# Relation layers: TensorE sums a slot's tiles by neighbouring block in PSUM, and VectorE adds them with one operation

## The diff under test

PE's side of a slot in the relation layers is now `sum_near`: it loads eight offsets into registers (from `tile_at`, a table that DVE computes once, behind the first graph layer), waits for DVE's add of the slot two before (`sum_added`, which replaces `tile_added` there), writes zeros over the slot's two banks with two matmuls, waits for the one-hots, and adds each product at its offset. DVE's side is `add_near`: one register load and one operation of 768 columns in place of eight of 96. The first block of each slot (`slot_at`) is a copy kept from the first layer's table. The branch for a set flag keeps `sum_edges`.

```diff
+        slot_at = sloc[0:1, 0:GROUPS].bitcast(I32)
+        tile_at = src_col[0:1, :].bitcast(I32)
...
+        near_bank = [psum[:, 2 * i * BANK:2 * (i + 1) * BANK] for i in range(2)]
+        near_sums = [a.rearrange("p (i w) -> p i w", w=P)[:, :, 0:D] for a in near_bank]
...
+            def sum_near(g, n, t0):
+                at = values_of(pe, tile_at, t0, GT, 0, (GT - 1) * P)
+                pe.wait_ge(sum_added, n + 1)
+                pe.sem_inc(begun, 1)
+                for i in range(2):
+                    nc.tensor.matmul(near_sums[g % 2][:, 4 * i:4 * i + 4, :], no_row[:, :],
+                                     col_no[:, 0:4 * D].rearrange("p (i w) -> p i w", i=4), start=True, stop=True)
+                pe.wait_ge(onehot_ready, GROUPS + n + 1)
+                pe.sem_inc(begun, 1)
+                for j in range(GT):
+                    nc.tensor.matmul(near_bank[g % 2][:, bass.ds(at[j], D)], onehot[:, g % 2, j * P:(j + 1) * P],
+                                     rows[:, g, j, 0:D], start=False, stop=True, skip_group_check=True).then_inc(rows_free, 1)
+
+            def near_round(l, it, also=None):
+                r = l * ROUNDS + it
+                for g in range(SLOTS):
+                    pe.wait_ge(gathered[g], (ROUNDS + r + 1) * (16 * GT))
+                    sum_near(g, r * SLOTS + g, (it * SLOTS + g) * GT)
+                    if also is not None:
+                        also(g)
...
                 with pe.Fori(0, ROWS_A) as row:
-                    sum_round(ROUNDS + row, lambda g: turn(row, g))
+                    near_round(0, row, lambda g: turn(row, g))
...
+            then(V.tensor_copy(slot_at, slot_base))
...
+                def add_near(it, g):
+                    n = (it + l * ROUNDS) * SLOTS + g
+                    b = values_of(dve, slot_at, it * SLOTS + g, 1, 0, NB - GT)[0]
+                    dve.wait_ge(rows_free, n * GT + ((GROUPS + 1 + SLOTS) * GT))
+                    dve.wait_ge(sum_added, n + 2)
+                    a = acc[:, bass.ds(b * D, GT * D)].rearrange("p (i w) -> p i w", w=D)
+                    V.tensor_tensor(a, a, near_sums[g % 2], ALU.add).then_inc(sum_added, 1)
...
+            at_slot = tile_at.rearrange("a (s j) -> a s j", j=GT)
+            then(V.tensor_tensor(at_slot, tiles_dst[0:1, PADT:PADT + T].rearrange("a (s j) -> a s j", j=GT),
+                                 slot_at.unsqueeze(2).broadcast_to([1, GROUPS, GT]), ALU.subtract))
+            then(V.tensor_scalar(tile_at, tile_at, float(P), None, ALU.mult))
```

More of the change, by code:

```diff
@@ L1400, in sum_slot, with sum_round @@
                                      start=True, stop=True).then_inc(rows_free, 1)
-            def sum_round(r, also=None):
+            def sum_near(g, n, t0):
[17 more added lines that the diff above has]
+                        also(g)
+            def sum_round(r):
                 for g in range(SLOTS):
@@ L1405, in sum_round @@
                     sum_slot(g, r * SLOTS + g)
-                    if also is not None:
-                        also(g)
             def sum_edges(first):
@@ L1505, in _ @@
                 with pe.Fori(0, ROWS_A) as row:
-                    sum_round(ROUNDS + row, lambda g: turn(row, g))
+                    near_round(0, row, lambda g: turn(row, g))
                 transform(1)
                 with pe.Fori(0, NB - ROWS_A) as i:
-                    sum_round(2 * ROUNDS + i, lambda g: turn(i + ROWS_A, g))
+                    near_round(1, i, lambda g: turn(i + ROWS_A, g))
                 with pe.Fori(0, 2 * ROUNDS - NB) as i:
-                    sum_round(2 * ROUNDS + NB - ROWS_A + i)
+                    near_round(1, NB - ROWS_A + i)
                 pe.wait_ge(operand_made, 4)
@@ L1965, in sum_edges, with sum_near, slot_onehot @@
                 add_slot(ROUNDS - 1, SLOTS - 1)
+            def sum_near(l, places_of):
+                def slot_onehot(it, g):
+                    make_onehot(g, (it + (1 + l) * ROUNDS) * SLOTS + g, places_of(it * (SLOTS * GT) + g * GT))
+                def add_near(it, g):
[5 more added lines that the diff above has]
+                    V.tensor_tensor(a, a, near_sums[g % 2], ALU.add).then_inc(sum_added, 1)
+                slot_onehot(0, 0)
+                for g in range(1, SLOTS):
+                    slot_onehot(0, g)
+                    add_near(0, g - 1)
+                with dve.Fori(0, ROUNDS - 1) as i:
+                    for g in range(SLOTS):
+                        slot_onehot(i + 1, g)
+                        if g:
+                            add_near(i + 1, g - 1)
+                        else:
+                            add_near(i, SLOTS - 1)
+                add_near(ROUNDS - 1, SLOTS - 1)
+                dve.wait_ge(sum_added, (l + 1) * GROUPS + 2)
             V.tensor_tensor(blocks(h), blocks(h), acc_and_n[:, :].rearrange("p (b w) -> p b w", w=RS)[:, :, 0:D],
@@ L2037, in silu_and_norm, with relation_layer @@
                     dve.sem_inc(hT_in, 1)
-            def relation_layer(l, first):
+            def relation_layer(l, first=None):
                 then(V.memset(acc[:, :], 0.0))
@@ L2049, in relation_layer @@
                 projected(2 + l, tab, None, bias2[:, l, :])
-                sum_edges(first, lambda t: loc_dst[:, bass.ds(t, GT)])
+                if first is None:
+                    sum_near(l, lambda t: loc_dst[:, bass.ds(t, GT)])
+                else:
+                    sum_edges(first, lambda t: loc_dst[:, bass.ds(t, GT)])
                 for lo, hi in PARTS:
@@ L2148, in _ @@
                 silu_and_norm()
+                dve.sem_inc(sum_added, 1)
                 for l in range(2):
-                    relation_layer(l, (1 + l) * ROUNDS)
+                    relation_layer(l)
                 dve.wait_ge(rows_counted, NB + 1)
```

## The computation

```
for l in range(L):                                   # L = 2
    xb = h.reshape(N, B, S)                          # B = 8 blocks of S = 12 features
    transformed = jnp.einsum('nbi,rbio->rnbo', xb, weights[l]).reshape(R, N, D)   # R = 8 relations
    msg = transformed[etype, src] * edge_norm
    agg = jax.ops.segment_sum(msg, dst, num_segments=N)
    h_new = agg + h @ loop_w[l] + bias[l]
    h = jax.nn.relu(h_new) if l < L - 1 else h_new
```

## Baseline

| what | us |
|---|---|
| median of 3 executions without the profiler | 7451.0 (7447.78 to 7455.83) |
| the profiled execution: its span, first to last instruction | 8461.5 |
| first graph layer's pass over the edges, of the profiled span | about 1555 to 3135 |
| first relation layer, slots | about 3800 to 5045 |
| second relation layer, slots | about 5153 to 6411 |
| dense steps at the end | about 6460 to 8460 |

### Its profile

How to read it: one execution, slowest core, us unless ns; L and a number is a source line. 1 busy time by engine, 2 the same in 40 slices (tenths; PEclk the granted TensorE clock), 3 DMA queues, 4 the chain that set the end, 5 groups by cost and what they waited for, 6 DMA issues and landing times.

```text
span 8461.5 us, 137122 instructions
## 1 busy us (share of the span) xinstructions
PE 5291.4 (63%) x43763; PEld 4245.3 (50%) x43764; DVE 2665.6 (32%) x6088; ACT 1602.0 (19%) x3471; POOL 3312.3 (39%) x3299
## 2 busy tenths in 40 slices
PE   3332332466666668884444445444445999999998
PEld 2111111233333338873333334333335999999998
DVE  5000001577767663232222222222223111111111
ACT  2221121013455641021111112111110000000000
POOL 2555556656555530006666654666661000000000
PEclk7655565578777788895665567666657999999999
DMA  6111111623333335442222243222225666666665
GB/s 256 47 46 42 48 45 47 70 60 79 82 82 90 87 52 179 141 151 63 64 64 62 71 67 120 71 64 71 64 60 127 200 198 198 200 198 198 200 198 164
DMA packets 532598, 914.46 MB, mean 108 GB/s; under 512 B 223705, under 2 KB 366058, under 8 KB 532254
## 3 DMA queue, kind: packets, MB, share of 16 engines
q1 hardware_dynamic: 285816, 621.27, 23.8%
q0 software_dynamic: 104896, 162.89, 9.4%
q10 hardware_dynamic: 141670, 128.06, 4.9%
HBM read 705.38 MB, written 205.67 MB: 108 GB/s over the span
## 4 chain that ended last, share of the span: by engine, by line
PE 48%; another core or an unknown queue 23%; issue 13%; DVE 7%; ACT 4%; DVEq 2%; POOL 1%; ACTq 1%; DMA 1%; POOLq 0%; SPq 0%
PE bank L1454 28%; PE bank L1319 4%; PE bank L1399 3%; PE bank L1308 2%; PE bank L1480 2%; PE bank L1161 2%; PE bank L1472 2%; PE bank L1431 2%; DVEq L1898 1%; ACT staged_records L912 1%; ACT own_term L901 1%; ACT staged_records L1083 1%; POOL rec_dst L771 1%; DVE rows L1867 1%
## 5 line engine op out<-in xcount | busy, mean ns | idle before, releaser
L786 POOL DMA_INDIRECT rows<-relation_table,staged_rows x1664 | 1642.8, 987 | 1652.0 <-DMA staged_rows<-table_rows_of_tiles 808.7
L1454 PE MATMUL bank<-own_term,h_transposed 128*128 128x192 f16 x16464 | 1379.1, 247 | 56.1 <-DMA h_transposed<-edge_counts_T 33.5
L1454 PEld LDWEIGHTS bank<-own_term,h_transposed 128*128 128x128 fp8e4 x16464 | 1365.7, 98 | 57.5 <-issue 56.6
L786 POOL DMA_INDIRECT rows<-node_table,records_in x832 | 880.1, 1058 | 695.8 <-PE bank L1308 408.7
L1454 PE MATMUL bank<-own_term,staged_records 128*128 128x192 f16 x12348 | 1032.4, 246 | 0.0
L1454 PEld LDWEIGHTS bank<-own_term,staged_records 128*128 128x128 fp8e4 x12348 | 1020.0, 98 | 0.0
L771 POOL DMA_INDIRECT rec_dst<-staged_records,staged_record_rows x781 | 771.4, 988 | 622.3 <-ACT staged_record_rows L921 387.0
L1399 PE MATMUL bank<-rows,onehot 128*128 128x96 f32 x3328 | 637.9, 351 | 494.4 <-issue 386.7
L1950 DVE TENSOR_TENSOR edge_sums<-edge_sums,bank 128x96 f32 x1664 | 421.4, 253 | 1542.6 <-PE bank L1399 638.1
L1399 PEld LDWEIGHTS bank<-rows,onehot 128*128 128x128 f32 x3328 | 574.7, 258 | 549.3 <-issue 538.8
L1472 PE MATMUL bank<-ident,staged_records 128*128 128x128 bf16 x2401 | 273.8, 276 | 806.2 <-ACT staged_records L1083 629.9
(11 more groups left out here) (346 smaller groups left out, 5311.7 us busy)
## 6 DMA issues: line engine op xcount, KB each, us to landing
h_transposed<-edge_counts SPq DMA_DIRECT2D x280, 784.0 KB, 4.2
staged_records<-edge_counts SPq DMA_DIRECT2D x210, 784.0 KB, 4.2
h_transposed<-edge_counts_T SPq DMA_DIRECT2D x56, 784.0 KB, 4.3
rec_dst<-records_in SPq DMA_DIRECT2D x80, 520.0 KB, 7.1
records_in<-rec_dst SPq DMA_DIRECT2D x104, 400.0 KB
edge_counts_T<-staged_records ACTq DMA_DIRECT2D x343, 112.0 KB
staged_records<-edge_counts_T ACTq DMA_DIRECT2D x49, 784.0 KB
edge_counts<-staged_records ACTq DMA_DIRECT2D x49, 784.0 KB
```

The costliest lines, as they stand in the source:

```text
L786: pool.indirect_dma_start(out=rows[:, g, j, 0:D], out_offset=None, in_=source, in_offset=at(ap=index(g, j), axis=0)).then_inc(gathered[g], 16)
L1454: last = nc.tensor.matmul(banks[j][:, 0:2 * D], slots[c][:, at:at + P], z[:, c * SB + i, :], start=(c == 0 and i == 0), stop=(c == SG - 1 ...
```

## Timing with the edit

New time over old: 0.9941, so faster.

The changed kernel takes 7409.2 us (median of 4 runs, 7407.5 to 7414.4) where the kernel before takes 7452.1 (7447.8 to 7455.8): a ratio of 0.9941, with a 95% interval of 0.9930 to 0.9953. That is 43 us faster. The prediction had 7451 and no change as the likeliest case; its range, 7380 to 7530, holds the time, though not by its likeliest case.

What follows compares the result with a forecast made beforehand. The prediction took POOL's unbroken chain of gathers to bound the relation layers, with PE and DVE changes hidden behind it. Its terms summed to 0 + 0 + 0.2 = 0.2 us on 7451.0, so 7451 us, range 7380 to 7530.

Steps and rivals of the forecast that it cites:

- no change: Likeliest case: no difference that can be told, under about 15 us; 7451 us, 50 in 100.
- POOL's gathers set the pace, and the waits were the recording's.: Relation layers: POOL's gathers give 10.0 to 10.4 us a slot; its 357 us of waits are a cost of recording.
- The rival of real waits: Faster: PE's and DVE's handshake holds POOL up without the profiler too; 7273 us, at best 7094; 10 in 100.
- DVE's saving is off the path.: Adds in the relation layers: DVE saves 2.07 us a slot, worth nothing on the path, covered by POOL's pace.
- PE gets 2.1 us a slot longer.: PE in the relation layers: register load 1.2 us plus zeros 0.88, bounds 1.5 to 2.9, still below POOL's pace.
- The layers' ends and the tables cost nothing.: After each layer's last gather PE's 2.1 more and DVE's 2.07 less give 0.0 us; the tables add 0.2.
- The loss is 0.34 us a slot now.: Relation layers, kernel before: gathers lengthened by meeting one-hots lose 70 us over 208 slots; could be 0 to about 1.0.
- They start net about 0.3 earlier, within -1.2 and +0.5.: DVE's one-hots per slot: PE's end 2.1 us later, adds and start 2.07 + 0.34 earlier, net about 0.3 earlier.
- Nothing fixes the place.: Held against the one-hots falling worse (19 in 100): nothing fixes where one-hots fall among the gathers 1.25 us apart.
- The faster rival: One-hots fall better among the gathers, the loss going towards 0: at most -70 us, typically -35, 7416 us; 15 in 100.
- the slower one: One-hots fall worse into the gathers: loss up to 1.0 us a slot, up to +137 us, typically +45, 7496; 19 in 100.

Runs made afterwards that it cites:

- e7: The changed kernel with the place numbers that one-hots are compared with in PSUM, not SBUF, and PE waiting for one-hots ahead of its zeros: 7348.2 us.
- e11: The kernel before, with its row of place numbers in PSUM instead of SBUF and nothing of the change: 7356.8 us.
- undisturbed before: The kernel before, unchanged, profiled again without the earlier profile's standstills: span 7451.0 us, measured time 7452.7 us.
- e9: The changed kernel with seven VectorE operations added ahead of each wide add, reading the sums and writing where nobody reads: 7481.3 us.
- e6: The changed kernel with five VectorE operations added ahead of each wide add, reading the sums and writing where nobody reads: 7424.3 us.

## Afterwards

### Why the prediction was wrong

**POOL's gathers set the pace, and the waits were the recording's.** Right. The profile again of the same kernel has a span of 7451.0 where the earlier trace rows came from one of 8461.5; its register operations in the adds all take 0.040 to 0.045 us, none 1.07. The rival of real waits was rightly set apart.

**DVE's saving is off the path.** Right in itself: 223 us less of work, and with nothing held up the layers of e7 and e11 are equally long. What it left out is that an edit off the path can move what holds the path up.

**PE gets 2.1 us a slot longer.** Too much. The term was the register load at 1.2 and the zeros at 0.88. Measured on the changed kernel (duration ns min/median/max):

```profile
L555 PEldq TENSOR_LOAD <-source_column x208: 587/592/609, 3111.2 to 5349.9; - x104
```

The load takes 0.59 and the two matmuls of zeros 0.80 from first to last. From the end of a slot's last gather to its first product it is 3.1 us in a typical slot where it was 1.75, so 1.35 more, and the products themselves take 3.56 for 3.72. PE never became the bound, as said.

**The layers' ends and the tables cost nothing.** Right: from the last gather of the first layer to the first of the second 106.6 us for 106.1, behind the second layer's last gather 2070 for 2070.

**"The loss is 0.34 us a slot now."** This is the first step that failed. The 70 us were read from a profile in which the standstills let PE finish most slots' products 17 to 34 us behind their last gather, where it is 5.4 to 8.5 in undisturbed before, so that the one-hots fell elsewhere among the gathers. Undisturbed they cost 99 us, 0.48 a slot. With the sawtooth as read above, the mean over all places is about 0.44 a slot (an estimate) and not the 0.6 that the prediction held against it: the loss wasn't low, so nothing spoke for "worse" over "better". Alone this wouldn't have changed the forecast, as the next step shows. Durations of single operations could be carried over from the disturbed profile; a loss that hangs on where two engines' operations meet could not.

**"They start net about 0.3 earlier, within -1.2 and +0.5."** The second step that failed, and the one that decides. DVE's part was 2.5 earlier (2.07, and 0.42 of start), nearly as forecast; PE's was 1.2 later, not 2.1. In the first layer the one-hots of two slots in four moved from 9.1 and 9.5 us behind the last gather to 7.8, and those of a third from 9.1 to 6.1 (there PE's products take 2.0); only behind the column sums, where PE comes late, they stayed (12.1 and 12.0). Put into the chain of gathers described above (an estimate), the one-hots of undisturbed before lose 100 us unmoved and 59 when each comes 1.25 us earlier, 41 less (48 were measured). With 0.3 they lose 91, 9 less: "no change", as forecast. So the term for PE, 2.1 for a measured 1.2, stands between the forecast and the 43 us. Most of it is one load, 0.59 for 1.2, whose duration in this place no row of the kernel before showed. But the load put right alone, which makes it 0.9 earlier, would still have given "no change" (1 to 4 us less in the chain): the small terms beside it, the zeros at 0.80 for 0.88 and the products at 3.56 for 3.72, decide as much. Between 0.6 and 1.25 us earlier the chain goes from 26 us more to 41 less, so a sum of durations good to a few tenths of a microsecond can't forecast this loss.

**"Nothing fixes the place."** The third, and the one behind the chances. PE begins when a slot's last gather has landed, and VectorE follows PE by fixed durations. In the changed kernel two slots of four have their one-hots 7.8 us behind the last gather, 80% of them within 0.1 to 0.5 us of each other, and a gather starts each 1.25 us after it. The place is fixed, and is a sum of durations (here those of undisturbed before): landing and wait 1.75, products 3.72, start 0.25, adds 3.03, start 0.34, together 9.1.

The faster rival, the one-hots fall better, had 7416 at 15 in 100. The time was 7409. Its mechanism was right, and so was that of the slower one, as e9 shows at 7481. That the time came out near its 7416 is luck: the figure was half of the 70 us, which were themselves read too low. "No change" had 50 in 100, and by the chain that wasn't too much for the stated bounds: from 0.5 us later to 1.2 earlier (so the two bounds are read here) the time would lie within 15 us of before at a little under 60% of all moves. The measured 1.25 lies at the edge of those bounds, where the chain falls steeply.

### What to carry to other kernels

Before costing an edit at nothing because its engine waits anyway, look for what its operations do to the engine that sets the pace. If a VectorE operation holds up GpSimd's gathers, each microsecond by which it moves counts by its phase, in both directions, and a gain from that belongs to the phase and not to the edit: here the order of two lines, in the kernel before, brought 38 us where the whole change brought 43. Take the coupling away (an operand in PSUM, 98 us together with the change and 91 without it) before tuning anything by it. And take where two engines meet only from a profile whose span agrees with the time.

### What the runs showed of the hardware that was not expected

- Whether a gather is held is decided within about 0.02 us: starting 0.04 us behind two-source one-hots it took 0.94, at 0.06 behind 1.96. Short of that step the one-hots are held instead, for up to 0.08 us (1.30 for 1.22). e6 seems to sit on such a step: its five times are 7407, 7410, 7424, 7425 and 7426. That the phase is what parts them was not tried.
- An operation with one operand in SBUF (fp32, 1024 columns, 0.69 us) also holds a gather that is up to 0.55 us under way: it ends 0.12 us behind the operation. One that starts under it ends 0.82 behind, as with the one-hots. When the operation comes 0.55 to 0.8 us into a gather, it is the operation that is held: it took up to 0.93 us, and the gather 0.95. A rule of the Trainium skill bears on this, SBUF — State Buffer, section Who interferes with whom: a tensor_scalar can enter a mode that contends for the whole pair of ports shared with GpSimd, where the one that issues first has the pair for its whole instruction and the other blocks fully, while two inputs in SBUF contend with reads alone. That each of the two holds the other up agrees with that. That a gather 0.2 to 0.55 us under way is held by an operation that came later doesn't, if the gather has the pair for its whole length; it would fit a gather that reads at its start and writes later. This is argued and not shown, and which mode the operation ran in no run here shows.
- The one-hots take 1.22 us, undisturbed by a gather, whether their first operand lies in SBUF or in PSUM, in pieces of 32 columns.
- A load of eight words into PE's registers took 0.59 us in the relation layers, one of five words 1.23 in the first graph layer, in the kernel before as in the changed one. What makes the shorter one slower wasn't looked into.
- Four 96-column adds of a PSUM and an SBUF operand take 0.75 us when nothing is waited for between them, eight with a wait each 3.03.
